# One block for three stages, routing in two halves, and a tail turned by TensorE

### What does this kernel compute?

```python
xn = _layernorm(x, axis=-1)
x = x + attention(xn, qkv_w, out_w, bias_p, bias_a, rope_freqs) + ffn(xn, Wg, w1, w2)
...
# attention: 16 heads of 64, rotary q and k, bias -p*log1p(a*|i-j|), softmax, values, out @ out_w.T
attn = jax.nn.softmax(scores + kb[None], axis=-1)
...
# ffn: 16 experts, capacity C = 256 tokens each, every token goes to its best expert, in token order
idx = jnp.argmax(gate, axis=1)
loc = jnp.sum((jnp.cumsum(onehot, axis=0) - 1) * onehot, axis=1)
dispatched = jnp.zeros((E, C + 1, d), dtype=x.dtype).at[idx, loc_pad].set(xr)
h = jax.nn.relu(jnp.einsum('ecm,emf->ecf', dispatched, w1))
expert_out = jnp.einsum('ecf,efm->ecm', h, w2)
```

### What does the change do?

Attention returns its five engine programs as the other stages do, and all three stages stand in one block; two waits on `o_sb` keep attention off the buffers that the last expert still uses. In prepare, the choice of expert and slot is made for tokens 0 to 2047 and for 2048 to 4095 separately, and each half has its own run of 16 scatters. The zeroing of `slots_dram` is issued by GpSimd after its first two groups of tiles, the attention weights are loaded behind other batches, and each of the first four loads of expert weights waits for a quarter of the turned attention weights and not for all. ScalarE makes fewer of the logarithms (for the position bias) ahead of the experts and the sines inside them. At the end, heads 2 and 3 of the last quad and the last context are turned by TensorE into PSUM and split from there, and the last batch is stored in two halves.

```diff
-        attention(nc, sem, x, out, xt_dram, xcur, x_loaded, o_stored, expert_dram, source_dram, gate_dram, ident, wt, wot, trig,
-                  score_scale, y_scale, strips)
+        with ExitStack() as third:
+            attention_on = attention(nc, sem, third, x, out, xt_dram, xcur, x_loaded, o_sb, o_stored, expert_dram, source_dram,
+                                     gate_dram, ident, wt, wot, trig, score_scale, y_scale, strips)
+        block = whole.enter_context(nc.Block())
+
+        @block.sync
+        def _(sp):
+            prepare_on["sync"](sp)
+            experts_on["sync"](sp)
+            attention_on["sync"](sp)
+
...
+    ORDER = [k * (NW // KT) + 2 * third + c for third in range(3) for k in range(KT) for c in range(2)] + list(range(NW, NW + NWO))
...
-                sp.dma_start(rows, zeros[:].unsqueeze(1).to_broadcast([P, 8, M])).then_inc(slots_zeroed, 16)
-        sp.wait_ge(w_ps, NW + NWO)
+            if b in WEIGHTS_BEHIND[0:3]:
+                q = WEIGHTS_BEHIND.index(b)
+                third = wraw[:, 8 * q:8 * q + 8, :]
+                sp.dma_start(third, qkv_w[q * H * D:(q + 1) * H * D].rearrange("(t p) m -> p t m", p=P)).then_inc(ld_w[q], 16)
+            elif b == WEIGHTS_BEHIND[3]:
+                sp.dma_start(wo_raw, out_w.rearrange("(t p) n -> p t n", p=P)).then_inc(ld_w[3], 16)
         for r in range(2):
             sp.wait_ge(xt_stored[r], 16 * (NB // 2))
         for r in range(2):
             for w in range(2):
+                sp.wait_ge(w_ps, (NW + NWO) // 4 * (2 * r + w + 1))
                 load_expert(sp, raw, w, w1, w2, r, r, ld_we[r][w])
         sp.wait_ge(gate_ready, 1)
...
+            if g < 2:
+                pool.wait_ge(zero_ready, 1)
+                for i in range(2 * g, 2 * g + 2):
+                    rows = slots_dram[i * 1024:(i + 1) * 1024, :].rearrange("(p r) m -> p r m", p=P)
+                    pool.dma_start(rows, zeros[:].unsqueeze(1).to_broadcast([P, 8, M])).then_inc(slots_zeroed, 16)
         pool.wait_ge(slots_zeroed, 64)
-        pool.wait_ge(placed, 1)
-        pool.wait_ge(xn_ready, NT * len(BY_VECTOR) // GT)
-        pool.wait_ge(xn_act, NT * len(BY_SCALAR) // GT)
-        pool.wait_ge(xn_pool, NT * len(BY_POOL) // GT)
-        for t in range(NT):
-            scatter(nc, slots_dram, scatter_to, xa, t).then_inc(scattered, 16)
+        for h in range(2):
+            pool.wait_ge(placed, h + 1)
+            pool.wait_ge(xn_ready, (h + 1) * HALF * len(BY_VECTOR) // GT)
+            pool.wait_ge(xn_act, (h + 1) * HALF * len(BY_SCALAR) // GT)
+            pool.wait_ge(xn_pool, (h + 1) * HALF * len(BY_POOL) // GT)
+            for t in range(h * HALF, (h + 1) * HALF):
+                scatter(nc, slots_dram, scatter_to, xa, t).then_inc(scattered, 16)
...
-            if b >= 3 and b < NB - 1:
-                squares(b - 3)
+            if b == 3:
+                squares(0)
+            elif b == 5:
+                squares(1)
         keep_logits(NB - 1)
+        squares(2)
+        squares(3)
+        logs(act, range(1, 4))
 
...
+        def hot(h):
+
+            dve.wait_ge(logits_ready, (h + 1) * NB // 2)
+            dve.wait_ge(dist_ready, 3)
+            values, eq, low = half(logits, h), half(rt[:, 0], h), half(lanes, h)
+            top, first = half(col[:, 0, :], h), half(col[:, 3, :], h)
+            link(nc.vector.tensor_reduce(top, values, AX_X, ALU.max))
+            link(nc.vector.tensor_tensor(eq, values, spread_half(top), ALU.is_equal))
+            link(nc.vector.tensor_tensor(eq, eq, low, ALU.mult))
+            link(nc.vector.tensor_reduce(first, eq, AX_X, ALU.min))
+            nc.vector.tensor_tensor(half(onehot_t, h), low, spread_half(first), ALU.is_equal).then_inc(onehot_ready, 1)
+            link(nc.vector.tensor_scalar(half(col[:, 5, :], h), first, float(C), float(E * C), ALU.mult, ALU.add), now=False)
+
+        def keep_counts(h):
+            dve.wait_ge(counted, h + 1)
+            nc.vector.tensor_copy(counts[:, h], psw[1][:, 0:2 * P]).then_inc(counts_sb, 1)
+
+        def place(h):
+
+            dve.wait_ge(located, h + 1)
+            found = psw[1][:, 2 * P:4 * P].rearrange("p (t e) -> p t e", e=E)
+            at, over, to = half(col[:, 4, :], h), half(col[:, 6, :], h), half(col[:, 7, :], h)
+            link(nc.vector.tensor_tensor(half(rt[:, 0], h), found, half(onehot_t, h), ALU.mult))
+            link(nc.vector.tensor_reduce(at, half(rt[:, 0], h), AX_X, ALU.add))
+            link(nc.vector.tensor_scalar(over, at, float(C), None, ALU.is_ge))
+            link(nc.vector.scalar_tensor_tensor(out=to, in0=over, scalar=float(2 * E * C), in1=at, op0=ALU.mult, op1=ALU.add))
+            nc.vector.tensor_tensor(half(scatter_to, h), to, half(col[:, 5, :], h), ALU.add).then_inc(placed, 1)
+
         nc.vector.memset(eps[:], EPS)
...
+        for g in range(1, GROUPS - 1):
             statistics(g)
             transposed_low(2 * g - 2)
             normalise(g)
             transposed_low(2 * g - 1)
+        statistics(GROUPS - 1)
+        hot(0)
+        transposed_low(NB - 4)
+        keep_counts(0)
+        normalise(GROUPS - 1)
+        place(0)
+        transposed_low(NB - 3)
         angles()
         transposed_low(NB - 2)
         transposed_low(NB - 1)
 
...
+        def places(h):
+
+            pe.wait_ge(onehot_ready, h + 1)
+            pe.wait_ge(const_ready, 3)
+            at = 2 * P * h
+            for c in range(2):
+                last = nc.tensor.matmul(psw[1][:, c * P:(c + 1) * P], onehot[:, at + c * P:at + (c + 1) * P], onesh[:], start=True, stop=True)
+            last.then_inc(counted, 1)
+            if h:
+                pe.wait_ge(sq_done, 4)
+                pe.wait_ge(shifted, 1)
+                nc.tensor.matmul(psg[:, 0, E:E + 4], ones[:], wsq[:], start=True, stop=True).then_inc(n2_ready, 1)
+            pe.wait_ge(counts_sb, h + 1)
+            nc.tensor.matmul(psw[1][:, 2 * P:4 * P], before[:], onehot[:, at:at + 2 * P], start=True, stop=False)
+            for c in range(2 * h + 2):
+                later = SW - S - c * P + at
+                last = nc.tensor.matmul(psw[1][:, 2 * P:4 * P], counts[:, c // 2, c % 2 * P:c % 2 * P + P], later_tiles[:, later:later + 2 * P],
+                                        start=False, stop=(c == 2 * h + 1))
+            last.then_inc(located, 1)
+
...
-            if before_rows:
-                squares(n + 1, r)
-                if r == 0:
-                    logs(act, range(9, 13))
             if there(e + 1):
                 rows_high(n + r, 1 - r)
             if there(e + 2) and not before_rows:
                 squares(n + 1, r)
             if there(e):
-                if e < 4:
-                    logs(act, (((13 + e) % H),))
+                if e < H - 8:
+                    logs(act, ((9 + e) % H,))
+                elif e < H - 5:
+                    sines(act, e - H + 8)
                 biases(e)
                 rows_out(n, r)
 
-        logs(act, range(1, 9))
+        squares(0, 0)
+        squares(0, 1)
...
+        sp.wait_ge(filled, 1)
+        load_routes(0)
+        over_quads(quad)
+        for i in range(2):
+            sp.wait_ge(x_free, fills_before(NB - 1, PAIRS) + 1 + i)
+            two = slice(2 * i, 2 * i + 2)
+            sp.dma_start(out[NB - 1].rearrange("(t p) m -> p t m", p=P)[:, two], yacc[:, two]).then_inc(y_stored, 16)
+        sp.wait_ge(y_stored, 16 * (NB + 1))
...
+        def last_pair_high():
+
+            wait(act, pv_done, 2 * (LAST - 1))
+            act.wait_ge(last_turned, 1)
+            for q in range(2):
+                nc.scalar.copy(pt_dma[:, LAST % 2, 0, q].rearrange("p k c -> p (k c)"), ps_s[q][:]).then_inc(last_hi, 1)
+
+        def end_high(i):
+
+            act.wait_ge(end_turned, i + 1)
+            two = slice(2 * i, 2 * i + 2)
+            bank = (ps_x, ps_s[2])[i]
+            nc.scalar.copy(ot[:, 0, two].rearrange("p t k c -> p (t k c)"), bank[:]).then_inc(end_hi, 1)
...
+        dve.wait_ge(o_sb, E)
...
+        last_pair_low()
+        pair_low(LAST)
+        end_low(0)
+        read_context(LAST_UNIT)
+        read_y(NB - 1, 0, 0, fills_before(NB - 1, PAIRS))
+        end_low(1)
+        read_y(NB - 1, 0, 1, fills_before(NB - 1, PAIRS) + 1)
...
+        def turn_last_pair():
+
+            for q in range(2):
+                pe.wait_ge(exp_done, 4 * LAST + 3 + q)
+                for kt in range(TPB):
+                    last = nc.tensor.transpose(ps_s[q][:, kt * P:(kt + 1) * P],
+                                               prob[:, (2 * LAST + 1) % 3, q, kt * P:(kt + 1) * P], ident[:])
+            last.then_inc(last_turned, 1)
+
+        def turn_end(i):
+
+            pe.wait_ge(ctx_read, LAST_UNIT + i)
+            if i == 0:
+                pe.wait_ge(x_free, fills_before(NB - 1, PAIRS))
+            bank = (ps_x, ps_s[2])[i]
+            for c in range(2 * 2):
```

(174 more changed lines are left out.)

1041 lines of the change are left out of this document (493 added, 548 removed).

### What did one profiled run look like?

One profiled execution on the slowest core, in us unless ns is written; L12 is line 12 of the kernel. 1 busy time (PEld: TensorE's weight loads), 2 busy tenths in 40 slices (PEclk: granted clock), 3 DMA queues, 4 the chain that ended last, 5 costly groups with the idle time before them and its releaser, 6 DMA issues.

```text
span 1190.6 us, 35533 instructions
## 1 busy us (share of the span) xinstructions
PE 1069.1 (90%) x14451; PEld 774.3 (65%) x14451; DVE 998.9 (84%) x2034; ACT 1013.6 (85%) x2011; POOL 826.4 (69%) x482
## 2 busy tenths in 40 slices
PE   3623999997889999999999999999999999999884
PEld 2412988886456666666766676667666766676663
DVE  8764999995788888889888888888888888988872
ACT  4695998994399999899899999998999999989981
POOL 4174010000698999899999998999989988998741
PEclk8765999999999999999999999999999999999986
DMA  7874667670237566756766665585677557656563
GB/s 259 307 228 147 211 232 254 220 252 28 53 64 152 110 107 134 129 96 107 162 97 113 138 137 95 103 153 116 102 130 156 96 103 140 128 96 126 111 105 71
DMA packets 390322, 165.80 MB, mean 139 GB/s; under 512 B 340754, under 2 KB 380703, under 8 KB 390160
## 3 DMA queue, kind: packets, MB, share of 16 engines
q1 hardware_dynamic: 377136, 143.22, 55.7%
q0 software_dynamic: 4352, 12.41, 3.2%
q10 hardware_dynamic: 8672, 7.90, 2.1%
HBM read 58.79 MB, written 21.00 MB: 67 GB/s over the span
## 4 chain that ended last, share of the span: by engine, by line
PE 42%; ACT 12%; DMA 7%; issue 6%; POOL 6%; DVE 1%; POOLq 0%; ACTq 0%; SPq 0%
PE ps_s L1465 9%; PE ps_x L1421 9%; PE ps_o L1498 8%; PE ps_t L1478 7%; ACT prob L1218 6%; PE ps_x L1440 6%; PE ps_x L1431 4%; DMA pt_dma<-prob_parts 4%; DMA ot<-ctx_parts 3%; ACT pt_pe L1202 2%; POOL prob_parts L1093 2%; POOL parts L1087 1%; ACT ctx_parts L1239 1%; ACT val_hi L1181 1%; ACT proj L1176 1%
## 5 line engine op out<-in xcount | busy, mean ns | idle before, releaser
L1218 ACT ACTIVATE prob<-prob,neg_max 128x512 f32<-128x512 f32 x512 | 364.3, 714 | 4.7 <-DVE neg_max L1339 2.6
L1339 DVE CUSTOM_DVE_ANT_0 prob<-ps_s,strips,score_scale 128x512 f32<-128x512 f32 x512 | 359.8, 745 | 5.1 <-PE ps_s L1465 3.8
L1093 POOL TENSOR_TENSOR prob_parts<-prob,prob_parts 128x1024 f16<-128x1024 f32 x128 | 273.8, 2139 | 73.7 <-ACT prob_parts L1208 73.4
L1465 PE MATMUL ps_s<-parts 32*128 32x512 f16 x3072 | 190.3, 378 | 1.0 <-DVE parts L1385 1.0
L1345 DVE SCALAR_TENSOR_TENSOR pt_pe<-ps_t,pt_pe 128x1024 f16<-128x1024 f32 x128 | 155.8, 1217 | 40.4 <-ACT pt_pe L1202 40.4
L1421 PE MATMUL ps_x<-xcur,wqkv_hi 128*128 128x512 f16 x480 | 143.3, 380 | 6.2 <-DVE pt_dma L1305 1.3
L1478 PEld LDWEIGHTS ps_t<-ident,prob 128*128 128x128 f32 x1024 | 110.4, 142 | 57.0 <-issue 38.6
L1083 POOL TENSOR_TENSOR rot<-prods 128x1024 f32<-128x1024 f32 x61 | 144.3, 2365 | 2.7 <-DVE prods L1305 2.7
L1478 PE MATMUL ps_t<-ident,prob 128*128 128x128 f32 x1024 | 140.7, 281 | 2.3 <-DVE pt_pe L1345 2.3
L1208 ACT CAST prob_parts<-prob 128x1024 f16<-128x1024 f32 x128 | 133.9, 1046 | 4.0
L703 POOL DMA_DIRECT2D expert_dram<-xa x16 | 14.3, 894 | 174.5 <-ACT xa L748 174.5
(11 more groups left out here) (206 smaller groups left out, 2579.6 us busy)
## 6 DMA issues: line engine op xcount, KB each, us to landing
raw<-in_L_ffn_w_dram SPq DMA_DIRECT2D x32, 1024.0 KB, 7.0
xa<-in_L_attn_x_dram SPq DMA_DIRECT2D x8, 512.0 KB, 8.9
xt_dram<-xth SPq DMA_DIRECT2D x8, 512.0 KB, 5.6
slots_dram<-zeros SPq DMA_DIRECT2D x4, 1024.0 KB, 9.9
xa<-slots_dram SPq DMA_DIRECT2D x16, 256.0 KB, 5.3
expert_dram<-xa POOLq DMA_DIRECT2D x16, 256.0 KB, 6.2
xcur<-xt_dram SPq DMA_DIRECT2D x8, 512.0 KB, 4.7
res<-in_L_attn_x_dram ACTq DMA_DIRECT2D x8, 512.0 KB, 4.1
```

What stands on the lines that cost most here:

```text
L1093: nc.gpsimd.tensor_tensor(prob_parts[:, n % 2, 1], prob[:, (2 * n + 1) % 3], prob_parts[:, n % 2, 0], ALU.subtract).then_inc(prob_lo, 1)
L1218: nc.scalar.activation(prob[:, s % 3, q, :], prob[:, s % 3, q, :], ACT.Exp, bias=neg_max[:, 2 * (s % 3) + q:2 * (s % 3) + q + 1], scale=-1 ...
L1339: nc.vector.tensor_tensor_reduce(prob[:, s % 3, q, :], ps_s[u][:], strips[:, HG * j + u, start:start + S], score_scale[:, 0:1], 3.0e38, AL ...
L1465: last = nc.tensor.matmul(ps_s[h][:], parts[rows, 2 * F % 5, a, f, t * P:(t + 1) * P], parts[rows, (2 * F + 1) % 5, c, f, :], start=(i == ...
```

### What were the times without the change?

| what | value |
|---|---|
| three runs, median (range) | 1191.67 us (1190.81 to 1193.94) |
| the profiled execution: time, span | 1192.37 us, 1190.6 us |
| granted TensorE clock, mean over the span | 0.956 of full speed |
| busy over the span: TensorE, VectorE, ScalarE, GpSimd | 90%, 84%, 85%, 69% |
| TensorE busy in 80 to 110 us | 2.26 of 30 us |
| TensorE busy in 130 to 280 us (experts) | 149.97 of 150 us |
| TensorE busy in 280 to 290, 290 to 300 us | 10.00, 3.98 us |
| TensorE busy in 1160 to 1170, 1170 to 1180, 1180 to 1190.6 us | 5.63, 1.46, 5.48 us |
| DMA engines' busy share in 20 to 40, 40 to 60 us | 0.99, 0.78 |
| chain of waits, shares: TensorE, ScalarE, DMA, GpSimd | 42%, 12%, 7%, 6% |

### What was predicted before the run?

The prediction took three stretches where no engine is full to lie on the path, with experts and the loop over quads unchanged. Gains of 16 - 1 + 7 + 12 = 34 us gave 1157 us, 8 times in 10 between 1147 and 1168 us.

### Faster or slower?

Run time went down by 3.2%.

| kernel | median (range) of the runs | ratio to the kernel before, 95% interval |
|---|---|---|
| before | 1192.33 us (1190.81 to 1193.94, 4 runs) | 1 |
| changed | 1154.42 us (1153.81 to 1157.24, 4 runs) | 0.9684 (0.9668 to 0.9699) |

What follows compares the result with a forecast made beforehand.

Steps and rivals of the forecast that it cites:

- fourth term: Inside the experts: at most 1 us of the start's gain comes back through logarithms and sines made there.
- The start of the experts: Before the first expert matmul: scatters in halves let experts start near 95 us; gain 16 us.
- From experts to attention: TensorE between stages: one block removes the 6 us wait, higher clock adds about 1 us; gain 7 us.
- The end: After the last probabilities: about 11 us of TensorE transposes and short steps replace 23.5 us, plus half a store; gain 12 us.
- The way to the other side: Prepare, experts, end: zeroing meets full DMA engines, logarithms delay every expert 2 us, tail gives half; 1196 us; slower 0.03.

### Why was the prediction right, and where it was off?

The prediction was 1157 us (1147 to 1168); the kernel takes 1154.42 us. The 37.9 us come from three places where TensorE waited: the start of the experts (15.5 us by the traces), the passage from experts to attention (7.6 us) and the end (13.9 us). The prediction had a term for each, of the right sign and cause, and sized the last one too small. Its fourth term, 1 us back inside the experts, had half of its cause wrong, and a stretch that had no term moved as well.

**The start of the experts, 16 us forecast, 15.5 measured.** This is the largest part of the outcome, and it needs the split of the scatters: with all 32 started only once both halves are placed, and everything else of the change kept, the first expert matmul came at 112.2 us and not at 95.4, and the kernel took 1171.9 us. GpSimd issues a scatter every 1.28 us as a rule, so the row of them took 43 us before and takes 41 us now; half of it runs while the second half of the tokens is still being routed. The prediction estimated that the first half would be placed at 44 us and that the experts would start near 95 us; it was placed at 45.7 us and they start at 95.4. It also said that ScalarE's chain would end close to the scatters, and that chain proved to be the later of the two: four more logarithms ahead of it moved the start by 3.3 us and the time to 1159.2 us. The rows alone would have allowed a start at about 94.6 us, by the 2.6 us that the kernel before took from turning the rows to the first matmul. The prediction put the whole 16 us down to the scatters, on the ground that no engine is full in the stretches that change. That is not so for ScalarE, which was busy for 19.8 of the 20 us from 80 to 100 us in the kernel before. There the split of the first expert's weights ended at 100.8 us, so the scatters in halves with nothing else would have brought about 9.5 us (an estimate; no run shows it). The rest, some 6 us by the same estimate, came from ScalarE's shorter work ahead of the experts. The next gain in this stretch is therefore not to be had from the scatters alone.

**Inside the experts, 1 us back forecast, 0.2 to 1.3 measured.** The prediction put it down to logarithms and sines together. With only four logarithms inside instead of eight nothing came back. What is left are the sines and what VectorE does with them. TensorE has two waits inside the experts that the kernel before has not, of 0.6 and 0.8 us, and all seven traces of the changed kernel and its variants have both. The timeline of ScalarE in the changed kernel, 194 to 200 us, shows what stands ahead of the first:

```profile
197.38 0.18 ACT L803 ACTIVATION_READ_ACCUMULATOR junk_e<-raw 128x1 f32 x1
197.58 1.28 ACT L325 ACT_TABLE_LOAD   x1
198.88 0.63 ACT L325 ACTIVATE trig<-trig 128x512 f32<-128x512 f32 x1
```

The table load and the first sine take 1.9 us where a logarithm takes 1.03, on an engine that had no time to spare with a logarithm in each expert (68.9 of 70 us busy from 110 to 180 us), and TensorE waits up to 205.64 us. Ahead of the second wait, which ends at 251.19 us, VectorE does two instructions that stood before the experts in the kernel before, at 79.42 and 80.14 us, and that went inside with the sines:

```profile
243.57 0.68 DVE L335 TENSOR_TENSOR trig<-trig 128x512 f32<-128x512 f32 x1
244.29 0.43 DVE L337 TENSOR_SCALAR trig<-trig 128x512 f32<-128x512 f32 x1
```

That is argued from the traces; no run took the sines out. How much of the 1.5 us shows in the time depends on the clock at the start of the experts: the stage took 180.3 us before, 181.6 in the first trace of the changed kernel and 180.5 in its second, with a granted clock of 0.90 and 0.94 over 96 to 120 us. The Trainium skill, "ScalarE: Activation LUTs", section "What ACT_TABLE_LOAD costs", gives about 1283 ns for the load and about 1380 ns for a drain beside it. The load agrees with the 1.28 us above; of the drain nothing is seen here, since the sine starts 0.02 us behind the load, and the measurement decides.

**From experts to attention, 7 us forecast, 7.6 in the traces.** TensorE waited 6.02 us at the change of blocks and came out of the wait at a lower clock (0.66 over 290 to 300 us); both went. With a block of its own put back for attention the wait was 6.35 us and the first 24 matmuls took 7.96 us instead of 5.19, together 9.3 us by VectorE's first split, and the time was 1166.9 us. The prediction had 1 us for the clock; it was 1.5 us between before and after, and 2.8 us in that run.

**The end, 12 us forecast, 13.9 measured.** This is the term that was too small. The prediction set 11 us of short steps in the place of 23.5 us behind the last exponential, and wrote 12 us for that and the store of half a batch, which had no figure of its own. The steps take 10.4 us, so 13.1 us go there, and the store takes 2.6 us behind the last result and not 3.4, 0.8 us more. Part of the 13.1 us is TensorE's clock: in the kernel before, TensorE was busy for 1.46 of the 10 us from 1170 to 1180 us while it waited for the DMAs, and then did the 12 output matmuls in 2.76 us, twice, with a granted clock of 0.50, the lower of its two levels (1.2 GHz). They take 1.31 and 1.50 us now, at a granted clock of 1.00 (2.4 GHz). With the whole old end put back (the last pair of heads and the last context turned by DMAs, the last batch stored at once) the kernel took 1170.4 us and 27.0 us passed behind the last exponential; with only the last pair's way through GpSimd and its DMA put back it was 1160.6 us and 18.0 us, against 13.0 us in the changed kernel.

**What was in no term: 2.8 us in the last batch.** Between the two traces this batch got shorter, with the same work less one copy in the last quad. That copy, and the wait for its input, stood between the last two exponentials: 1.87 us lie between their starts in the kernel before and 0.72 now, so up to 1.15 us can be the change's. The rest cannot be told from chance: in a second trace of the changed kernel the batch was 4.0 us longer than in the first, and so longer than before the change, with a granted clock of 0.74 and 0.63 in stretches of 5 us where the first trace has 1.00. In both traces TensorE had waited 2.4 us for a transposing DMA just ahead of the place where they part. The Trainium skill, "TensorE: Matmul & The Clock Gate", section "Part 1: The HAM clock gate (the "warmup" mystery)", says that the number of slow matmuls at the start of a kernel differs between runs of the same kernel; the same is seen here in the middle of one, 1.47 us and 2.28 us for the same 24 matmuls.

**The sum.** 15.5 - 1.3 + 7.6 + 13.9 is 35.7 us for the four stretches that had a term, against 34 forecast, and the rest up to the 38.4 us of the two traces is the last batch, where the kernel before had a granted clock of 0.66 from 1145 to 1155 us. (From 1191.67 us, the 34 us lead to 1157.7 us, which the prediction wrote as 1157.) The three large parts undone one by one cost 15.6, 9.5 and 14.7 us by their ratios, 39.8 us in all against 37.9 for the change as a whole. Each ratio is known to 0.3 or 0.4%, 4 to 5 us, so the three account for the outcome within the noise; a further cause of a few us would not be seen in the ratios, and the cut of the traces shows none.

**The way to the other side** did not come about. The prediction saw a slower kernel, 1196 us, where the earlier zeroing meets full DMA engines and holds up the first half, where ScalarE's logarithms delay every expert by 2 us, and where the end gives only half. The earlier zeroing did fill the DMA engines in the first 20 us (0.86 busy and not 0.68), but the first half was placed at 45.7 us, and the second at 61.1 us where all tokens had been placed at 59.9, 1.2 us later and no more, and GpSimd was still busy with the first half then. The waits inside all 16 experts came to 1.5 us, and the end gave 13.9 us.

### What carries over to other kernels?

A row of instructions with a fixed price each, on an otherwise idle engine, is shortened by starting it earlier on the part of the data that is ready; find out before how far the next chain lies behind it. Here it lay about 10 us behind, and only because that chain was shortened as well did the start move by 15.5 us. At the two ends of a kernel, and between its stages, TensorE has nothing to hide a wait behind, so a way through a slower engine and a DMA that costs little in the steady loop costs its full length there, and the lower clock of the engine that waits comes on top. A gain or a loss of 1 to 4 us in one stretch should be looked for in a second trace of the same kernel before it is explained.

### What did the runs show of the hardware?

- The change of blocks cost 6.02 and 6.35 us of TensorE's time in the two traces that have it. The last store of the old block was issued 1.0 us into this wait in both, and the first matmul of the next block came 5.0 and 5.3 us after that.
- An indirect scatter of 128 rows kept GpSimd for 0.97 us and the next one followed 0.30 us later, with few exceptions of up to 1.3 us in the changed kernel (2.0 us in the kernel before), whether the DMA engines were 0.80 busy (40 to 60 us) or 0.34 (80 to 90 us). With all 32 in one run again, the last one landed 2.29 us after the start of its issue.
- The executions of one kernel differed by up to 7.7 us (1161.49 to 1169.21 us with attention in its own block), with a granted clock of TensorE over the span of 0.976 in the fastest and 0.970 and 0.971 in the two slowest. The order is not strict: of the changed kernel, one execution took 1159.22 us at 0.973 and another 1157.06 us at 0.972.
